# Value products of a half in one run of 32, with a probability buffer for each unit and a new order of calls

### What does this kernel compute?

```python
h = relu(layernorm(x)); x = x + L0(h)   # rel = adj.T * (q k^T), rows divided by their norm; rel v
h = relu(layernorm(x)); x = x + L1(h)   # 8 heads of 32: masked softmax(q k^T / sqrt(32)) v, then Wo
h = relu(layernorm(x)); x = x + L2(h)   # GAT: softmax(leaky_relu(s1 + s2) * adj) h', elu(. + beta h)
h = relu(layernorm(x)); x = x + L3(h)   # max over neighbours of relu(A + C - A), with A = adj x
```

### What does the change do?

probsT gets a slot for each of the eight units. `weigh_values` does a half's four units in one call (32 instructions) where it did two units, and waits for the copies of all four. e_masked and att2b are dropped: the masked values overwrite e_leaky and the weighted attention overwrites att2, with a wait in `softmax2` for the transposes of the group before. The calls of the iteration are laid out anew on all five engines; `softmax2` moves from behind `norm1` of one iteration to the end of the iteration before.

```diff
@@ -211,15 +211,13 @@
         probs = sb("probs", [P, 4, HQ, N])
         sums = sb("sums", [P, UNITS, HQ])
         rsums = sb("rsums", [P, UNITS, HQ])
-        probsT = sb("probsT", [P, 4, HQ, N])
+        probsT = sb("probsT", [P, UNITS, HQ, N])
         attT1 = pair("attT1", [P, C, COLS])
         hp = sb("hp", [P, GB, D + 2])
         s_true = sb("s_true", [P, GB, 2])
         e_leaky = sb("e_leaky", [P, GB, N])
-        e_masked = sb("e_masked", [P, GB, N])
         max2, negmax2, sum2, rsum2 = (sb(n, [P, GB]) for n in ("max2", "negmax2", "sum2", "rsum2"))
         att2 = sb("att2", [P, GB, N])
-        att2b = sb("att2b", [P, GB, N])
         att2T = sb("att2T", [P, GB, N])
         e_z = sb("e_z", [P, GB, D])
         maxA = sb("maxA", [P, GB])
@@ -418,22 +416,22 @@
 
             def iteration(i):
                 g0, g1, g2, g3, g4, g5 = (i.ahead(-lag) for lag in range(LAST + 1))
-                spill_queries(g2, 0)
                 stack_keys(g2, 0)
+                turn0(g0, 0)
                 stack_queries(g2, 0)
+                turn0(g0, 1)
                 spill_keys(g2, 1)
-                turn0(g0, 0)
-                turn0(g0, 1)
+                load(i.ahead(1), 0)
+                stack_keys(g2, 1)
+                spill_queries(g2, 1)
+                stack_queries(g2, 1)
                 turn1(g1, 0)
                 turn1(g1, 1)
-                spill_queries(g2, 1)
-                stack_keys(g2, 1)
-                stack_queries(g2, 1)
-                load(i.ahead(1), 0)
                 turn2(g3, 0)
+                turn2(g3, 1)
                 store(g5, 0)
                 spill_keys(g1, 0)
-                turn2(g3, 1)
+                spill_queries(g1, 0)
 
             iterations(iteration)
             for p in range(2):
@@ -574,23 +572,19 @@
                 last.then_inc(PT.filled.sem, 1)
 
             @for_group
-            def weigh_values(g, pair_):
-
-                units = (2 * pair_, 2 * pair_ + 1)
-                if units[0] % GB == 0:
-                    fill(PV, g, units[0] // GB)
-                pe.wait_ge(PT.drained.sem, PT.drained.at(g, units[-1] + 1))
-                if pair_ == 0:
+            def weigh_values(g, m):
+
+                fill(PV, g, m)
+                pe.wait_ge(PT.drained.sem, PT.drained.at(g, (m + 1) * GB))
+                if m == 0:
                     for n in range(2):
                         pe.wait_ge(R1[n].drained.sem, R1[n].drained.at(g, 3))
-                for u in units:
-                    m, b = divmod(u, GB)
+                for b in range(GB):
                     for h in range(HQ):
                         last = mm(PV.tensor[h * HD:(h + 1) * HD, b * N:(b + 1) * N],
-                                  v1[g.parity][:, b, m * P + h * HD:m * P + (h + 1) * HD], probsT[:, u % 4, h, :],
+                                  v1[g.parity][:, b, m * P + h * HD:m * P + (h + 1) * HD], probsT[:, m * GB + b, h, :],
                                   start=True, stop=True, tile_position=(0, h * HD))
-                if b == GB - 1:
-                    last.then_inc(PV.filled.sem, 1)
+                last.then_inc(PV.filled.sem, 1)
 
             @for_group
             def project_out(g, half):
@@ -618,7 +612,7 @@
                     fill(R2, g, 5)
                     pe.wait_ge(att2_ready.sem, att2_ready.at(g, 1))
                     for b in range(GB):
-                        last = transpose(R2.tensor[:, b * N:(b + 1) * N], att2b[:, b, :], ident[:])
+                        last = transpose(R2.tensor[:, b * N:(b + 1) * N], att2[:, b, :], ident[:])
                     last.then_inc(R2.filled.sem, 1)
                 else:
                     fill(R2, g, step)
@@ -636,60 +630,58 @@
 
             def iteration(i):
                 g0, g1, g2, g3, g4, g5 = (i.ahead(-lag) for lag in range(LAST + 1))
+                turn_probs(g3, 3)
                 layer2(g4, 1)
+
+                scores(g3, 7)
                 layer0(g1, 7)
-                weigh_values(g3, 1)
                 layer2(g4, 2)
-
-                scores(g3, 7)
                 turn_probs(g3, 4)
+                weigh_values(g3, 0)
                 layer2(g4, 3)
+                turn_probs(g3, 5)
                 queries(g2, 1)
                 layer2(g4, 4)
-                turn_probs(g3, 5)
-                values(g2, 0)
+
+                scores(g2, 0)
                 turn_probs(g3, 6)
-
-                scores(g2, 0)
                 layer0(g0, 0)
                 turn_probs(g3, 7)
-                weigh_values(g3, 2)
 
                 scores(g2, 1)
-                weigh_values(g3, 3)
-                values(g2, 1)
+                weigh_values(g3, 1)
+                values(g2, 0)
                 layer0(g0, 1)
                 project_out(g3, 0)
+
+                scores(g2, 2)
                 layer2(g4, 5)
-
-                scores(g2, 2)
                 layer0(g0, 2)
                 project_out(g3, 1)
                 layer2(g4, 6)
-                turn_probs(g2, 0)
+                values(g2, 1)
                 layer0(g0, 3)
                 layer2(g4, 7)
 
                 scores(g2, 3)
+                turn_probs(g2, 0)
+                layer0(g0, 4)
+
+                scores(g2, 4)
                 keys(g1, 0)
-                layer0(g0, 4)
+                layer0(g0, 5)
+                keys(g1, 1)
                 turn_probs(g2, 1)
-
-                scores(g2, 4)
+                layer3(g4, 0)
+
+                scores(g2, 5)
                 queries(g1, 0)
-                keys(g1, 1)
-                layer3(g4, 0)
-
-                scores(g2, 5)
-                layer0(g0, 5)
+                layer3(g4, 1)
                 turn_probs(g2, 2)
-                layer3(g4, 1)
+                layer0(g0, 6)
 
                 scores(g2, 6)
-                layer0(g0, 6)
                 layer2(g3, 0)
-                weigh_values(g2, 0)
-                turn_probs(g2, 3)
 
             iterations(iteration)
 
@@ -793,7 +785,7 @@
 
             @for_group
             def probs_out(g, u):
-                copy_out(PT, g, u, probsT[:, u % 4, :, :].rearrange("p h n -> p (h n)"))
+                copy_out(PT, g, u, probsT[:, u, :, :].rearrange("p h n -> p (h n)"))
 
             @for_group
             def attention_out(g, m):
@@ -821,8 +813,11 @@
             @for_group
             def softmax2(g, _):
                 act.wait_ge(negmax2_ready.sem, negmax2_ready.at(g, 1))
+
+                if counts(R2.filled.at(g.ahead(-1), 6)):
+                    act.wait_ge(R2.filled.sem, R2.filled.at(g.ahead(-1), 6))
                 for b in range(GB):
-                    last = activation(att2[:, b, :], e_masked[:, b, :], ACT.Exp, bias=negmax2[:, b:b + 1],
+                    last = activation(att2[:, b, :], e_leaky[:, b, :], ACT.Exp, bias=negmax2[:, b:b + 1],
                                       accum_out=sum2[:, b:b + 1])
                 last.then_inc(exp2_ready.sem, 1)
 
@@ -863,35 +858,33 @@
 
             def iteration(i):
                 g0, g1, g2, g3, g4, g5 = (i.ahead(-lag) for lag in range(LAST + 1))
+                attention_out(g4, 1)
                 norm1(g2, 0)
-                layer0(g1, 0)
-                softmax2(g5, 0)
-                attention_out(g4, 1)
+                layer0(g1, 1)
 
                 exps(g3, 0)
-                layer0(g1, 1)
+                layer2(g5, 5)
+                values(g3, 0)
 
                 exps(g3, 1)
-                layer2(g5, 5)
+                layer2(g5, 6)
 
                 exps(g3, 2)
-                layer2(g5, 6)
-                values(g3, 0)
-                probs_out(g3, 0)
                 layer0(g1, 3)
                 layer2(g5, 7)
                 norm2(g4, 0)
+                probs_out(g3, 0)
+                layer0(g1, 4)
+
+                exps(g3, 3)
                 keys(g2, 0)
-                layer0(g1, 4)
-
-                exps(g3, 3)
                 norm3(g5, 0)
+
+                exps(g3, 4)
+                norm0(g0, 0)
                 queries(g2, 0)
-
-                exps(g3, 4)
+                probs_out(g3, 2)
                 keys(g2, 1)
-                probs_out(g3, 2)
-                norm0(g0, 0)
                 layer2(g4, 0)
 
                 exps(g3, 5)
@@ -899,14 +892,16 @@
 
                 exps(g3, 6)
                 layer2(g4, 2)
+                probs_out(g3, 4)
                 attention_out(g3, 0)
-                probs_out(g3, 4)
                 layer2(g4, 3)
 
                 exps(g3, 7)
                 layer2(g4, 4)
+                probs_out(g3, 6)
                 queries(g2, 1)
-                probs_out(g3, 6)
+                layer0(g0, 0)
+                softmax2(g4, 0)
 
             iterations(iteration)
 
@@ -1139,7 +1134,7 @@
                 if counts(exp2_ready.at(g, 0)):
                     dve.wait_ge(exp2_ready.sem, exp2_ready.at(g, 0))
                 for b in range(GB):
```

(102 more changed lines are left out.)

### What does the profiler show before the change?

One profiled execution on the slowest core, in us unless ns is written; L12 is line 12 of the kernel. 1 busy time (PEld: TensorE's weight loads), 2 busy tenths in 40 slices (PEclk: granted clock), 3 DMA queues, 4 the chain that ended last, 5 costly groups with the idle time before them and its releaser, 6 DMA issues.

```text
span 1320.6 us, 33599 instructions
## 1 busy us (share of the span) xinstructions
PE 1174.1 (89%) x10263; PEld 842.4 (64%) x10263; DVE 1104.9 (84%) x4729; ACT 1112.8 (84%) x3673; POOL 981.3 (74%) x1260
## 2 busy tenths in 40 slices
PE   4489999999999999999999999999999999997653
PEld 2256766676676776666666776666666766665421
DVE  3457899999999999999999999999999989987642
ACT  3258999999999999999999999999999989988732
POOL 2357788888888888888888888888888888866521
PEclk7599999999999999999999999999999999999875
DMA  4254555566556565566555565566555565544210
GB/s 125 48 136 122 144 140 130 132 160 160 139 135 136 138 157 133 133 157 160 143 131 141 133 155 139 129 157 160 146 133 140 129 158 129 133 128 129 65 33 32
DMA packets 314211, 172.54 MB, mean 131 GB/s; under 512 B 213296, under 2 KB 297520, under 8 KB 314032
## 3 DMA queue, kind: packets, MB, share of 16 engines
q1 hardware_dynamic: 314032, 170.39, 51.2%
HBM read 69.67 MB, written 50.33 MB: 91 GB/s over the span
## 4 chain that ended last, share of the span: by engine, by line
ACT 35%; PE 35%; DVE 11%; issue 10%; POOL 6%; DMA 2%; SPq 0%; POOLq 0%; ACTq 0%; DVEq 0%
PE R L488 18%; ACT h L715 15%; ACT probs L790 9%; PE PT L573 4%; PE R L626 4%; PE O L488 3%; ACT att L825 3%; DVE att2b L1152 3%; ACT hp L703 2%; POOL rstd L1285 2%; POOL h_part_high L1299 2%; DVE attT_low L1116 2%; PE R L621 1%; DMA hT_low<-h_part_low 1%; ACT q L709 1%
## 5 line engine op out<-in xcount | busy, mean ns | idle before, releaser
L790 ACT ACTIVATE probs<-scores,negmax 128x128 f32<-128x128 f32 x1024 | 398.8, 398 | 47.5 <-DVE negmax L1097 47.4
L1379 POOL TENSOR_TENSOR probs<-probs,rsums 128x512 f32<-128x512 f32 x256 | 267.9, 1047 | 44.2 <-DVE rsums L1107 44.2
L715 ACT ACTIVATE h<-x,shift,rstd 128x256 f32<-128x256 f32 x512 | 265.8, 593 | 32.7 <-POOL shift L1287 32.7
L1097 DVE CUSTOM_DVE_ANT_0 scores<-S,mask 128x128 f32<-128x128 f32 x1024 | 234.6, 286 | 7.6 <-PE S L564 2.9
L1301 POOL TENSOR_TENSOR h_part_low<-h,h_part_high 128x1024 f16<-128x1024 f32 x96 | 205.2, 2138 | 5.5 <-issue 0.2
L790 ACT ACTIVATION_READ_ACCUMULATOR probs<-scores,negmax 128x1 f32 x1024 | 201.9, 197 | 0.0
L1010 DVE BATCH_NORM_STATS2 stats<-x 128x6 f32<-128x256 f32 x512 | 185.2, 415 | 9.5 <-DMA x<-in_x 5.0
L1299 POOL CAST h_part_high<-h 128x1024 f16<-128x1024 f32 x96 | 99.6, 1038 | 92.7 <-ACT h L715 92.7
L573 PE MATMUL PT<-ident,probs 128*128 128x128 f32 x1024 | 158.0, 277 | 6.1 <-POOL probs L1379 3.2
L573 PEld LDWEIGHTS PT<-ident,probs 128*128 128x128 f32 x1024 | 119.5, 144 | 24.8 <-issue 10.8
L1285 POOL TENSOR_TENSOR rstd<-veps,minus_half 128x4 f32<-128x4 f32 x128 | 129.5, 1012 | 0.0
(11 more groups left out here) (178 smaller groups left out, 3592.2 us busy)
## 6 DMA issues: line engine op xcount, KB each, us to landing
k_stack<-k_spill SPq DMA_DIRECT2D x192, 128.0 KB, 2.8
q_stack<-q_spill SPq DMA_DIRECT2D x192, 128.0 KB, 2.9
x<-in_x SPq DMA_DIRECT2D x32, 512.0 KB, 4.3
k_spill<-k SPq DMA_DIRECT2D x64, 256.0 KB, 3.2
q_spill<-q SPq DMA_DIRECT2D x64, 256.0 KB, 2.3
out<-x SPq DMA_DIRECT2D x32, 512.0 KB, 3.2
hT_high<-h_part_high SPq DMA_TRANSPOSE x96, 3.2
hT_low<-h_part_low SPq DMA_TRANSPOSE x96, 3.1
```

The source lines that it names most:

```text
L715: activation(h[n][:, b, :], x[:, b, :], ACT.Relu, bias=shift[n][:, b:b + 1], scale=rstd[n][:, b:b + 1]).then_inc(h_ready[n].sem, 1)
L790: last = activation(probs[:, u % 4, h, :], scores1[:, u % 2, h, :], ACT.Exp, scale=-1.0, bias=negmax[:, u, h:h + 1], accum_out=sums[:, u, ...
L1097: last = v.tensor_tensor_reduce(scores1[:, u % 2, h, :], S.tensor[:, h * N:(h + 1) * N], mask1[:], -1.0, BIG, ALU.add, ALU.min, negmax[:, ...
L1379: p.tensor_tensor(probs[:, u % 4, :, :], probs[:, u % 4, :, :], rsums[:, u, :].unsqueeze(2).to_broadcast([P, HQ, N]), ALU.mult)\
```

### How fast was the old version?

| what | us |
|---|---|
| median of 3 runs | 1319.92 (1317.09 to 1321.1) |
| the profiled execution's own time | 1322.61 |
| its span | 1320.6 |
| busy: TensorE / ScalarE / VectorE / GpSimd | 1174.1 / 1112.8 / 1104.9 / 981.3 |
| value products, busy in all (TensorE, L589) | 82.9 |
| copy of the turned probabilities, mean of one: VectorE / ScalarE | 0.684 / 0.597 |
| TensorE in 500 to 648 us, four iterations: waits for VectorE's weighted attention (att2b) | 2.5 |
| the same, waits for VectorE's low part of the key | 3.3 |

### What happened to the run time?

The kernel now needs 3.2% more time.

The changed kernel takes 1361.45 us (median of 4 runs, 1351.73 to 1368.93) against 1319.58 us, a ratio of 1.0317 with a 95% interval of 1.0266 to 1.0368. The profiled execution took 1365.87 us, its span is 1363.9 us.

The account below looks back on a forecast made before the run. TensorE was taken to bound the steady part, idling only about 1.6 us of each 37.08 us iteration. Gains of 11 + 22 - 14, about 19 us, were cut to 14 for unseen waits: 1306 us, range 1285 to 1331.

Parts of the forecast that it names:

- Fewer runs save 11 us of TensorE: Value products on TensorE: half of 93 weight-load entries, idle about 0.24 us each, disappear; about 11 us if passed on.
- The new order gives 22 us, half of two waits: TensorE's waits: exponentials ahead of normalisations and an earlier layer-3 product gain about half of at most 45 us, 22 us.
- The two waits named: On TensorE, 0.6 us for the weighted attention, some of 0.8 us for the key's low part; at most 45 us.
- A new wait of 0.45 us for the last copy, 14 us: Second merged run on TensorE needs the last turn's copy of about 0.68 us; some 0.45 us uncovered, 14 us in all.
- The strongest way to a slower end, 1336 us: Copy queues on VectorE behind masked maxima; TensorE loses over 1 us an iteration; about 1336 us; slower by over 0.3%: 0.26.
- The gains in order: Shorter TensorE waits from the new order of calls, counted as 22 us; absent in the strongest way to a slower end.

### Why was the prediction wrong?

Predicted were 1306 us, with a range of 1285 to 1331 us, and most weight on faster; 1361 us were measured.

**Main cause.** The new order of the calls costs more than the merge. With the merged runs in the old order the kernel took 1331.5 us, 13 us over the 1318 us before; the new order on top makes 1361.5 us. In the steady part the order keeps TensorE's work and lets it idle longer: in twenty steps it was busy 710.42 of 743.00 us before and 709.04 of 762.26 us after, and a step from group to group grew from 37.1 us to between 37.3 and 39.1 us. The order takes away two waits of TensorE, for the key's low part (26.6 us) and for most of the weighted attention (23.8 to 6.5 us), and brings some 85 us of others, for layer 3's normalised input from ScalarE, VectorE's last copy of the turned probabilities, the DMA of the query stack, ScalarE's copy of hp (layer 2's projected rows) and the DMA transposes of layer 1's normalised input (h1). Two parts of it have a number. The late query stack: with its transfer ahead of one transpose in SyncE's list the kernel took 1352.9 us, 8.5 us less by medians whose intervals overlap. The fill: the first group's first out-projection residual comes at 132.7 us, against 120.9 us before and 121.9 us with the merged runs in the old order.

**Fewer runs save 11 us of TensorE.** For the products alone the size was right: their busy time fell by 12.1 us (82.9 to 70.8), 0.19 us for each of the 64 runs less. The Trainium skill, page "TensorEngine Tiling (Array Packing)", section "Key Properties", says that changing the tiling mode drains TensorE; a saving with each run left out is in keeping with that, though no run shows the drain by itself. The step that failed was that TensorE passes it on. In the changed kernel its whole busy time did not fall: it was 1181.5 us where it had been 1174.1 us, and 709.04 us where it had been 710.42 us in twenty steady steps. In the old order it did fall, and the kernel was slower even so. With only the first half merged, in the old order, TensorE's busy time fell by 9.6 us and the kernel took 1326 us, 7 more than before: the removed run had covered ScalarE's copy of hp out of PSUM, the wait for that went from 2.4 to 18.4 us, and in the traced iterations the merged run stood in the chain of waits, in which no value products had stood.

**The new order gives 22 us, half of two waits.** This is the step that decided. The two waits named fell by 44 us in all, about as much as the most that it allowed for them (45 us), and the chain of waits left the exponentials of layer 2's attention, as it said; none of it reached the end. The prediction took half of a removed wait as gain and left the next wait without a price. The next waits cost more than the two; among them, putting other work ahead on ScalarE, VectorE and SyncE made the query stack late.

**A new wait of 0.45 us for the last copy, 14 us.** It is there and was sized too small: 0.66 us in each of 32 groups, 21.1 us. Nor does the time grow by that sum: in the old order the steady steps were 37.27 us without this wait (second half in two runs) and 37.29 us with it; in the new order, covering the copy by other products gave 4 us, inside the noise. With the queries early as well, the chain then ran through ScalarE, layer 1's normalisation and layer 0's product t, for which TensorE waited instead.

**The strongest way to a slower end, 1336 us.** It named the copy queued on VectorE behind the masked maxima, with TensorE losing over 1 us a group. It did not queue: VectorE started the last copy within 0.04 us of the end of its turn in all 32 groups. The gains in order did fail to come, but by other waits, and the time was 25 us too low.

**What the prediction did not look at.** SyncE's list and the ends of the launch. The query of the first half reaches its scores over a low part, a spill to DRAM, two sets of reads and SyncE's list, and in the old order it had time to spare: TensorE had no wait for that stack. In the new order ScalarE copies it behind layer 0's normalisation, VectorE takes it behind layer 3, and SyncE puts a transpose of 1.24 us ahead of its reads; 8.3 us pass from the end of VectorE's low part (643.7 us) to the scores (652.07 us), without a gap. The Trainium skill, page "DMA: Bandwidth & Descriptors", section "Anatomy of one DMA — SWDGE (gpsimd) path", says that DMA engines do not wait on semaphores and that the wait is the issuing sequencer's. That section follows a transfer issued by GpSimd; here SyncE issues, and the runs show that the place in its list counts: with the reads one place earlier the wait of 21.0 us fell to 3.1 us.

At the start, ScalarE's first normalisation of layer 1, which the scaling of the later weights follows, stands behind the next group's copies of layer 0's t: the first scaled weights (w1k_high) start at 56.3 us instead of 50.7 us. The granted clock of TensorE in 60 to 70 and 70 to 80 us (columns: stretch, length, busy us of TensorE, its weight loads, VectorE, ScalarE, GpSimd, clock, DMA), before:

```profile
60.00:70.00 10.00, 7.80 (x57) 5.48 (x55) 1.71 (x3) 1.98 (x3) 1.04 (x1) 0.73 0.00 0
70.00:80.00 10.00, 8.46 (x49) 5.38 (x48) 6.87 (x23) 4.72 (x8) 5.74 (x7) 1.00 0.57 167
```

and after:

```profile
60.00:70.00 10.00, 4.58 (x24) 2.56 (x25) 4.47 (x7) 0.60 (x1) 0.06 (x1) 0.50 0.14 27
70.00:80.00 10.00, 8.43 (x39) 4.94 (x37) 2.28 (x9) 1.37 (x2) 2.60 (x5) 0.50 0.00 0
```

After the change TensorE was busy 4.58 of 10 us and stayed at 1.2 GHz (0.50) to 80 us, where it had reached 2.4 GHz (1.00) by 70 us. The trace of a kernel that differs from the changed one in two swapped calls of TensorE gives a bound: its first scaled weights start at 56.7 us as well, its clock is 1.00 in 70 to 80 us, and the first residual comes at 128.0 us where it came at 132.7 us. Estimated from these two traces, some 5 of the 11.8 us go with the clock and 7 with the order. Why the clock stayed low in one launch and not in the other is not shown.

**What stays open.** With the query stack's reads one place earlier in SyncE's list and ScalarE's and VectorE's work on the queries moved ahead as well, the new order still takes 1353 us against the 1331.5 of the old order with the same runs: 6.7 us of fill and 13.3 us of steps by the two traces. The chain of waits there is one loop of 37.63 us over all compute engines. Covering its one wait for the copy took 0.1 us off a step, and moving products made the changed kernel slower (1391 us with the second half of the value projection earlier, 1396 us with the second half's value products in two runs around the scores). Which of the order's moves closes the loop was not found, and the new order was not tried with the four runs of before.

### What carries over to other kernels?

In a software pipeline with three engines over 90% busy, as here (TensorE 96%, ScalarE and VectorE 92% in the steady part before), a wait that a new order removes is no gain until the whole loop from one group to the next is shorter: read the loop, with SyncE's list in it, and price the next wait on each path. The same holds for a wait that a change adds: in the old order 21 us of it left the steady step as it was, to 0.02 us. Before work of one kind is gathered into one run, look at what the scattered pieces covered: here one hid a copy of 0.5 us, the other the last copy of 0.7 us. And look at the spacing of the steps: here it turned uneven when a transfer came onto the path, and most of the unevenness went when the queries were moved earlier.

### What was not expected of the hardware?

The steady steps before the change were equal to within 0.15 us but for one, with the chain of the traced iterations on compute engines alone, and spread from 37.3 to 39.1 us with a transfer on it; the landing of the query stack's transfers ranged from 2.3 to 4.7 us (median 2.8 us). The runs of the changed kernel spread over 17 us (1351.73 to 1368.93), those before over 4 us.
